# Retention layer of a two-block decoder: three re-orderings in one tile step

### Which function is being tuned?

```python
def _L1_attn_ref(x, WQ, WK, WV, WO, gamma, beta):      # x is the layer-normed input
    Q = jnp.einsum('bsd,hud->bshu', x, WQ)             # 16 heads of 16
    K = jnp.einsum('bsd,hud->bshu', x, WK)
    V = jnp.einsum('bsd,hud->bshu', x, WV)
    Q = xpos_rotate(Q)                                 # pairs (x0, x1) turned by an angle
    K = xpos_rotate(K)
    QK = jnp.einsum('bihd,bjhd->bhij', Q, K)
    QKD = QK * D[None]                                 # D: decay mask of each head
    R = jnp.einsum('bhij,bjhd->bihd', QKD, V)
    R = R.reshape(b, s, d)
    R = group_norm(R, gamma, beta, h)                  # mean and variance of each head
    y = R @ WO
    return y

x = x + _L1_attn_ref(_layernorm(x, axis=-1), ...)
```

### What was edited?

Three things are changed, all in the retention steps. TensorE turns the next rows (`turn_in`) ahead of the output product instead of behind it. The squares of the head outputs are computed by ScalarE straight from PSUM, after its copy of the same numbers, instead of by VectorE from SBUF; the semaphore `o_sb` therefore counts two for a tile. VectorE shuffles queries and keys (`swap`) ahead of normalising the rows instead of behind it. The counting tables are adapted.

```diff
@@ counting tables
-        "o_sb": (RET,), "rotated": ROTARY}
+        "rotated": ROTARY}
-            "dve_o": (2, 1, 1, 1, 1), "pool_r": ...
+            "o_sb": (0, 0, 0, 2, 0), "dve_o": (2, 1, 1, 0, 1), "pool_r": ...
@@ TensorE, step(), now.l == RET
                     if 1 in at:
                         project_values(at[1])
+                    if 3 in at:
+                        turn_in(at[3], at)
                     if late:
                         out_project(late, at)
-                    if 3 in at:
-                        turn_in(at[3], at)
@@ ScalarE, attended()
                     wait(act, "oT_out", tile.back(2))
-                    copy(o[:, tile.p].rearrange("p (h d) -> p h d", h=H),
-                         ps[:, B_O, 0:H * VW].rearrange("p (h d) -> p h d", h=H)[:, :, 0:HD]).then_inc(S["o_sb"], 1)
+                    src = ps[:, B_O, 0:H * VW].rearrange("p (h d) -> p h d", h=H)[:, :, 0:HD]
+                    copy(o[:, tile.p].rearrange("p (h d) -> p h d", h=H), src).then_inc(S["o_sb"], 1)
+                    if tile.back(1).l == RET:
+                        wait(act, "gn_var", tile.back(1))
+                    nc.scalar.activation(gsq.rearrange("p (h d) -> p h d", h=H), src, ACT.Square).then_inc(S["o_sb"], 1)
@@ VectorE, attended()
                     wait(dve, "o_sb", tile)
-                    link(tt(gsq, o[:, p], o[:, p], ALU.mult), 1)
                     nc.vector.tensor_reduce(gn[:, p, 0], gsq.rearrange("p (h d) -> p h d", h=H), AX.X,
                                             ALU.add).then_inc(S["gn_var"], 1)
@@ VectorE, late_step()
                 if late:
                     head_norm(late)
+                if 2 in at:
+                    swap(at[2])
                 if 3 in at:
                     normalise(at[3])
-                if 2 in at:
-                    swap(at[2])
```

More of the change, by code:

```diff
@@ L161 @@
         "gn_eps": (RET,), "gn_rstd": (RET,), "nm_sb": SOFTMAX, "m_out": SOFTMAX, "inj_sb": SOFTMAX,
-        "o_sb": (RET,), "rotated": ROTARY}
+        "rotated": ROTARY}
 PER_TILE = {"s_out": (2, 2, 2, 0, 2), "s_max": (2, 2, 2, 0, 2), "st_out": (2,) * 5, "probs": (2,) * 5, "pv_out": (2,) * 5,
             "dve_ln": (1, 1, 1, 1, 1), "dve_nm": (4, 1, 1, 0, 1),
-            "dve_o": (2, 1, 1, 1, 1), "pool_r": (2, 1, 2, 1, 1), "pool_m": (0, 2, 0, 2, 0)}
+            "o_sb": (0, 0, 0, 2, 0), "dve_o": (2, 1, 1, 0, 1), "pool_r": (2, 1, 2, 1, 1), "pool_m": (0, 2, 0, 2, 0)}
 N_PER_TILE = {"lg_out": (0, 1, 1), "lg_sb": (0, 1, 1), "n_base": (2, 1, 1), "n_sq": (0, 1, 0)}
```

### What did one profiled run look like?

How to read it: one execution, slowest core, us unless ns; L and a number is a source line. 1 busy time by engine, 2 the same in 40 slices (tenths; PEclk the granted TensorE clock), 3 DMA queues, 4 the chain that set the end, 5 groups by cost and what they waited for, 6 DMA issues and landing times.

```text
span 1397.9 us, 35660 instructions
## 1 busy us (share of the span) xinstructions
PE 1265.2 (91%) x13189; PEld 1061.5 (76%) x13189; DVE 837.1 (60%) x2007; ACT 570.2 (41%) x1272; POOL 625.7 (45%) x853
## 2 busy tenths in 40 slices
PE   5999989989999999989999999959998999938997
PEld 4767758977777788768899999947776788727886
DVE  3887834347888777756521121259975678783446
ACT  2555545424444555652222222224543445523331
POOL 4455531035565355530233333238783444427536
PEclk9999979989999999999999999989998999968999
DMA  7000000020000000000489999641000001027954
GB/s 271 3 2 0 2 31 1 1 94 17 14 15 3 6 18 11 17 16 16 183 313 322 352 322 324 225 143 32 1 17 9 25 24 31 17 73 262 400 195 147
DMA packets 47440, 138.14 MB, mean 99 GB/s; under 512 B 6958, under 2 KB 29679, under 8 KB 41137
## 3 DMA queue, kind: packets, MB, share of 16 engines
q1 hardware_dynamic: 33008, 110.64, 22.3%
q0 software_dynamic: 7536, 19.67, 4.0%
q10 hardware_dynamic: 6768, 6.16, 1.3%
HBM read 119.80 MB, written 17.83 MB: 98 GB/s over the span
## 4 chain that ended last, share of the span: by engine, by line
PE 56%; DVE 20%; issue 9%; POOL 7%; DMA 5%; ACT 2%; DVEq 0%; POOLq 0%; SPq 0%; ACTq 0%
PE ps L1120 11%; PE ps L1354 10%; PE ps L1038 8%; DVE negmax L1783 6%; PE ps L1366 5%; PE ps L1082 4%; DMA row_in<-rows_of,from_u 4%; PE ps L1062 3%; PE ps L983 3%; PE ps L986 2%; PE ps L924 2%; PE ps L1089 2%; PE ps L999 1%; PE ps L971 1%; DVE u L1762 1%
## 5 line engine op out<-in xcount | busy, mean ns | idle before, releaser
L1420 ACT ACTIVATE probsT_all<-ps 128x1024 f32<-128x1024 f32 x128 | 131.2, 1025 | 161.3 <-PE ps L986 161.3
L1783 DVE TENSOR_REDUCE negmax<-ps 128x8 f32<-128x1024 f32 x128 | 155.8, 1217 | 61.7 <-PE ps L983 61.4
L1354 PE MATMUL ps<-hT,w_tile 128*128 128x128 f32 x1304 | 161.5, 278 | 0.8 <-DMA w_tile<-in_w_f 0.6
L1354 PEld LDWEIGHTS ps<-hT,w_tile 128*128 128x128 f32 x1304 | 153.4, 193 | 3.2 <-issue 1.6
L986 PE MATMUL ps<-qe,kf 32*128 32x256 f32 x1280 | 151.9, 385 | 0.0
L983 PE MATMUL ps<-kf,qe 32*128 32x128 f32 x2048 | 148.5, 284 | 0.0
L983 PEld LDWEIGHTS ps<-kf,qe 32*128 32x128 f32 x2048 | 129.7, 190 | 1.9 <-issue 1.2
L986 PEld LDWEIGHTS ps<-qe,kf 32*128 32x128 f32 x1280 | 109.5, 187 | 3.9 <-issue 2.7
L2345 DVE TENSOR_TENSOR h_in<-ps,act_sb 128x512 f32<-128x512 f32 x39 | 27.0, 692 | 136.5 <-PE ps L1354 136.5
L1413 ACT ACTIVATE hT<-ps,vecs 128x128 f32<-128x128 f32 x142 | 47.2, 385 | 141.6 <-PE ps L1339 129.2
L701 POOL DMA_INDIRECT back_of<-be,to_u x39 | 39.4, 1010 | 137.0 <-DVE be L2358 137.0
(11 more groups left out here) (284 smaller groups left out, 3228.2 us busy)
## 6 DMA issues: line engine op xcount, KB each, us to landing
w_tile<-in_w_f SPq DMA_DIRECT2D x29, 1536.0 KB, 9.3
w_tile<-in_w_f SPq DMA_DIRECT2D x47, 385.0 KB, 7.0
y_back<-in_w_f SPq DMA_DIRECT2D x10, 1536.0 KB, 8.5
back_of<-w_odd ACTq DMA_DIRECT2D x47, 128.0 KB
ctxT<-in_ctxT SPq DMA_DIRECT2D x32, 128.0 KB, 2.1
rows_of<-nv SPq DMA_DIRECT2D x32, 128.0 KB, 1.7
w_even<-in_w_att SPq DMA_DIRECT2D x3, 1024.0 KB, 6.7
y_back<-back_of SPq DMA_DIRECT2D x6, 512.0 KB, 5.6
```

The costliest lines, as they stand in the source:

```text
L1354: last = mm(ps[:, 2 * which + at.two, fc * P:(fc + 1) * P], w[:, col:col + P], rowT[:, at.two, c, :], start=c == 0, stop=c == KC - 1)
L1420: nc.scalar.activation(half_of(probsT_all, half), ps[:, 2:4].rearrange("p b n -> p (b n)"), ACT.Exp, scale=HD ** -0.5).then_inc(S["probs"], 1)
L1783: nc.vector.tensor_reduce(m, ps[:, 0:2].rearrange("p b (h k) -> p (b h) k", h=HB), AX.X, ALU.max, negate=True).then_inc(S["s_max"], 1)
```

### How long did it take before?

| what | value |
|---|---|
| median of 3 runs | 1399.4 us (1397.3 to 1399.57) |
| profiled execution | 1399.71 us, span in the trace 1397.9 us |
| granted TensorE clock, mean | 0.966 of full speed |
| busy share of the span | PE 91%, PEld 76%, DVE 60%, ACT 41%, POOL 45% |
| stretch 940 to 1065 us (retention), 125.0 us | PE 114.65, DVE 102.13, ACT 56.92, POOL 93.36 us busy |
| stretch 985 to 1003 us, steady retention steps, 18.0 us | PE 16.87, DVE 15.90, ACT 9.78, POOL 14.63 us busy, clock 1.00 |

### What was predicted before the run?

The prediction took two equally long loops, TensorE's and GpSimd's, to bound the steady retention steps. Its sum was 14 steps of 0.3 us, 4.2 us less, for 1395.2 us, with a range of 1391.5 to 1398.8 us.

### What happened to the run time?

The edit hardly moved the run time (-0.31%).

| | kernel before | changed kernel |
|---|---|---|
| median of 21 runs each, us | 1397.33 (1393.01 to 1402.83) | 1392.44 (1388.72 to 1398.35) |
| ratio of the times | | 0.9969, 95% interval 0.9956 to 0.9982 |
| profiled execution, us; span in the trace | 1399.71; 1397.9 | 1392.22; 1390.4 |

The changed kernel is faster by 0.31%, or 4.3 us (0.0031 x 1397.33; 2.5 to 6.1 us by the interval). The two medians themselves lie 4.9 us, or 0.35%, apart; the text goes by the ratio and its interval.

A forecast was written before the change was run, and what follows sets the result against it.

The forecast's parts named there:

- Two loops, equally long: Steady retention steps: TensorE's loop and the loop through GpSimd, about 7.6 us from shuffle to shuffle, are equally long.
- The turning in runs in the stop while the values are copied: TensorE, ahead of the output product: turning in, 0.38 us, needs only oT and can run at about 1005.05, in the gap.
- 0.3 us a step, kept to the end: Retention steps: 14 steps of 0.3 us make 4.2 us, kept because the cross-attention behind is bound by TensorE.
- a relief of VectorE: Retention steps: VectorE loses 0.41 us of squares, which ScalarE, busy 9.78 of 18 us, takes at about 0.4 us.
- The feared slow case: Retention: later shuffle and reduction delay decay and weighing by 0.2 us in 16 steps, about 1402.5 us; chance of slower 0.06.

### Why was the prediction right, and where its terms were off?

The forecast was 1395.2 us (1391.5 to 1398.8), from 1399.4 before: 0.30% less. Measured were 1392.44 us beside 1397.33, a ratio of 0.9969: 0.31% less. That the time itself lies 2.8 us under the forecast comes mostly from the start: the 1399.4 were the median of three runs, 2.1 us above that of 21.

**Main cause.** In the retention steps two loops of dependent work were almost equally long: 7.58 us in the kernel before, 7.59 us with only TensorE's loop left as it was, 7.56 us with only GpSimd's. TensorE's loop was its own order of work with a stop of about 0.5 us ahead of the output product. GpSimd's loop was 6.4 us of its own work without a stop (two rotation products, the inverse root of the heads with 2.9 us, the inverse root of the rows), then 1.2 us of waiting for VectorE's normalising and the shuffle behind it. The change shortened both, and the step fell to 7.36 us; over 14 steps that is 3.1 of the 4.3 us.

**Two loops, equally long: right, and shown from both sides.** With the next rows turned in ahead of the output product, and nothing else changed, the step was 7.56 us, with the shuffle ahead of normalising and the squares on ScalarE, but the rows turned in behind the product as before, 7.59 us, and neither was faster in time (ratios 1.0012 and 0.9995). With the turning in alone and one GpSimd product cut from 1.09 to 0.64 us, by leaving out half of its columns, it was 7.36 us, and the time 0.27% below the kernel before (0.06 to 0.47%). So with either loop left as it was, nothing was gained.

**The turning in runs in the stop while the values are copied: right.** The prediction had the turning in (two transposes) fit between the end of one ScalarE copy and the end of the next. It was put at 1.36 us behind the start of the turning out and came at 1.42; the output product started at 1.82 us behind it in both kernels.

**0.3 us a step, kept to the end: too much, it was 0.22, and it was kept.** Taking the turning in (0.31 us) from behind the output product saves less than its length, since the weighing that now follows the product starts 1.03 us behind the product's start, while the turning in started 0.94 us behind it: 0.09 us is given back. Fourteen steps are 3.1 us, not 4.2. From one start of the transposes of head sums in the cross-attention (at 1109.42 us before, 1101.98 us after) to the end of the trace lay 288.5 us in the kernel before and 288.4 in the changed one, so nothing of it was lost behind.

**A term was missing: the steps that lead into the cross-attention.** There, for the last two retention tiles, VectorE's square started behind a GpSimd product that reads SBUF already in the kernel before, and took 1.09 us. The last of these squares, and TensorE's wait behind it in the kernel before, then the same wait in the changed kernel:

```profile
1066.19 1.04 POOL L782 TENSOR_TENSOR qe<-qf,const 128x512 f32<-128x512 f32 x1 [0.96 <-ACT kf L1413]
...
1066.42 1.09 DVE L1882 TENSOR_TENSOR v<-o 128x256 f32<-128x256 f32 x1 [1.62 <-ACT o L1412]
...
1069.47 0.61 PE L924 MATMUL ps<-mask_sb 64*128 64x256 bf16 x8 [1.15 <-DVE negmax L1783]
```

```profile
1062.03 0.61 PE L924 MATMUL ps<-mask_sb 64*128 64x256 bf16 x8 [0.29 <-DVE negmax L1786]
```

Between the transposes of head sums of the last retention tile and those of the first cross-attention tile lay 10.67 us in the kernel before and 10.66 with the turning in alone, but 9.81 in the changed kernel: 0.85 us. It was 9.82 both with shuffle and squares alone and with turning in and squares alone, so the squares' move by itself gives it. With the squares on VectorE, but one factor read from PSUM, it was 10.01, with both from SBUF in the same order 10.68: most of the 0.85 us is the meeting with GpSimd's product. The step ahead of it, between the last two retention tiles, at full clock, was 13.14 us with the turning in alone and 12.89 in the changed kernel: 0.25 us, for which no run shows the reason. With these 1.1 us the sum is 4.2 us, as forecast, so the total was hit partly because two errors of 1.1 us cancelled.

**The squares were read as a relief of VectorE; that is the smaller part of what they do.** The prediction counted 0.41 us less on VectorE and did not see that the moved shuffle lets GpSimd's product begin first. With the turning in and the shuffle moved and the squares left on VectorE, each square of the steady steps took 1.32 instead of 0.41 us, the step 8.49 us, and the kernel 0.89% more than before. Reading one factor from PSUM brought the square back to 0.42 us in the same place, and the step to 7.59. So of the 1.13 us between 8.49 and the 7.36 of the changed kernel, 0.90 are the meeting with GpSimd's product and 0.23 the relief. The Trainium skill, SBUF — State Buffer, section "Who interferes with whom", states that a VectorE instruction with two SBUF inputs contends with a GpSimd instruction that reads SBUF, and that the one issued later is blocked until the other is done, while one with at most one SBUF input, outside the modes that use two ports, does not contend. The traces agree in both halves: 1.32 us, ending 0.28 us behind GpSimd's product (a little less than the 0.41 us that the square takes alone), against 0.42 us with one factor in PSUM.

**The feared slow case did not come.** It was that the later shuffle and the squares on ScalarE delay the decay by 0.2 us in each of 16 steps (3.2 us, so 1402.6 us and not the 1402.5 that was written). In the changed kernel the shuffle does wait 0.52 us for ScalarE's copy, but ScalarE's square takes 0.39 us, as put, and is done before VectorE asks for it, and no steady step waits for the decay. The margin is thin: with 0.42 us more on VectorE it did wait, 0.29 us a step.

**The clock.** In the profiled execution of the kernel before, TensorE ran over 8 us of the step into the cross-attention at half clock, and the step took 16.57 us; with the turning in alone it took 13.14 at full clock. That is 3.4 of the 7.5 us by which the two traces differ, where the runs differ by 4.3.

### What carries over to other kernels?

Before closing a stop on the critical engine, first walk the waits of the other engines once around the loop: if one of them returns to its start after the same time, closing the stop alone gives nothing, and both must be shortened together. When instructions on VectorE are re-ordered, look at what GpSimd is released to start, and ask of every VectorE instruction with two SBUF inputs whether it now starts behind a GpSimd one; move it to ScalarE, or take one input from PSUM. Judge a change of a few tenths of a per cent by the length of its own step in the trace and by many runs, never by the span of one pair of traces.

### What did the runs show of the hardware?

- A VectorE product of 128x256 float32 with both inputs in SBUF took 0.41 us when it began ahead of a GpSimd product, and 1.32 us when it began 0.12 us behind one; with one input from PSUM it took 0.42 us in the same place.
- In the steady retention steps, behind the start of the four matmuls of 256 columns of the output product, the next group started after 0.94 us when it was two transposes, and after 1.03 us when it was the weighing of values with its 32-column weights. In a cross-attention step of both traces the same weighing started 0.96 us behind the same product, so the kind of the next group alone does not set the difference; what does is left open.
- TensorE's clock in the step into the cross-attention was 1.00 throughout in the changed kernel's execution and 0.50 for over 8 us in that of the kernel before. PE had been busy 3.18 and 3.01 of 4 us in the two stretches before it fell (1048 to 1056 us), with no stop longer than 1.0 us; it cost 3.4 us. In the changed kernel PE had been busy 2.64 of 4 us (1048 to 1052 us), and the clock stayed at 1.00. In the 21 runs of the changed kernel the times spread from 1388.72 to 1398.35 us, at mean clocks from 0.974 down to 0.966, the slower runs mostly at the lower clocks.
